# Norm moments one batch further ahead in three stages of a two-layer block

**Profiler page.** How to read it: one execution, slowest core, us unless ns; L and a number is a source line. 1 busy time by engine, 2 the same in 40 slices (tenths; PEclk the granted TensorE clock), 3 DMA queues, 4 the chain that set the end, 5 groups by cost and what they waited for, 6 DMA issues and landing times. The chain is left out here.

```text
span 3870.3 us, 60915 instructions
## 1 busy us (share of the span) xinstructions
PE 3350.1 (87%) x17120; PEld 1831.0 (47%) x17121; DVE 2496.0 (64%) x6032; ACT 1541.9 (40%) x2093; POOL 1302.2 (34%) x1668
## 2 busy tenths in 40 slices
PE   4999997887885999999699799999999653899998
PEld 3666665664552444444355323333333242566665
DVE  2555564885665878787255588888888376344444
ACT  0333322333442555555343246666666421111111
POOL 1354443224553333333365500000000144244444
PEclk7999998998996999999899889999999876999999
DMA  2000000002337333332255732222222375222221
GB/s 86 19 17 17 20 15 11 10 11 78 110 109 142 104 110 104 104 107 80 73 200 190 193 79 84 88 82 81 83 85 63 121 279 207 79 65 65 64 65 46
DMA packets 252796, 343.32 MB, mean 89 GB/s; under 512 B 36258, under 2 KB 214546, under 8 KB 252562
## 3 DMA queue, kind: packets, MB, share of 16 engines
q1 hardware_dynamic: 239826, 302.06, 25.8%
q0 software_dynamic: 9024, 36.86, 2.5%
q10 hardware_dynamic: 3840, 3.15, 0.7%
HBM read 211.66 MB, written 129.74 MB: 88 GB/s over the span
## 5 line engine op out<-in xcount | busy, mean ns | idle before, releaser
L1641 DVE TENSOR_REDUCE full_mx<-full_psS 128x1 f32<-128x512 f32 x1024 | 649.4, 686 | 63.2 <-PE full_psS L1499 60.8
L1597 ACT ACTIVATE full_pT<-full_psT 128x1024 f32<-128x1024 f32 x512 | 496.2, 1021 | 219.4 <-PE full_psT L1521 216.4
L1201 ACT ACTIVATE causal_pT<-causal_psT 128x1024 f32<-128x1024 f32 (+3 forms) x512 | 334.3, 705 | 233.1 <-PE causal_psT L1129 232.5
L1499 PE MATMUL full_psS<-full_ks,full_qs 96*128 96x512 bf16 x1024 | 361.9, 398 | 19.9 <-DMA full_ks<-parts_dram 19.7
L1309 POOL TENSOR_SCALAR_AFFINE_SELECT causal_pT<-causal_pT 128x256 f32<-128x256 f32 x512 | 205.0, 406 | 408.8 <-ACT causal_pT L1201 404.7
L1252 DVE TENSOR_REDUCE causal_mx<-causal_psS 128x1 f32<-128x384 f32 (+1 forms) x512 | 306.1, 620 | 37.4 <-PE causal_psS L1111 34.0
L1107 PE MATMUL causal_psS<-causal_ks,causal_qs 96*128 96x128 bf16 (+3 forms) x1024 | 282.0, 314 | 39.5 <-DMA causal_ks<-parts_dram 20.3
L1521 PE MATMUL full_psT<-full_qs,full_ks 98*128 98x512 bf16 x1024 | 304.2, 382 | 8.0 <-issue 4.2
L1538 PE MATMUL full_psO<-full_pT,full_vp 128*32 128x512 f32 x2048 | 273.6, 606 | 0.2
L1687 POOL TENSOR_TENSOR full_vp<-full_vd,full_one 128x1024 f32<-128x1024 f32 x16 | 30.3, 1892 | 722.2 <-DMA full_vd<-v_dram 722.2
L1499 PEld LDWEIGHTS full_psS<-full_ks,full_qs 96*128 96x128 bf16 x1024 | 94.5, 97 | 337.6 <-DVE full_mx L1641 236.1
(11 more groups left out here) (262 smaller groups left out, 5874.5 us busy)
## 6 DMA issues: line engine op xcount, KB each, us to landing
exp_rt<-rows_dram SPq DMA_DIRECT2D x68, 386.0 KB, 3.0
parts_dram<-rot_parts SPq DMA_DIRECT2D x16, 1536.0 KB, 6.0
causal_qs<-parts_dram SPq DMA_DIRECT2D x384, 64.0 KB, 2.2
parts_dram<-mid_parts SPq DMA_DIRECT2D x16, 1536.0 KB, 5.9
full_qs<-parts_dram SPq DMA_DIRECT2D x384, 64.0 KB, 2.2
causal_ks<-parts_dram SPq DMA_DIRECT2D x360, 64.0 KB, 2.2
full_ks<-parts_dram SPq DMA_DIRECT2D x360, 64.0 KB, 2.2
x_res<-in_x SPq DMA_DIRECT2D x16, 512.0 KB, 4.1
```

The lines of the kernel that those rows point to most:

```text
L1201: nc.scalar.activation(pT[:, u % 2, 2 * pr:2 * pr + 2, first_q(kt):T], psT[:, pr, :, first_q(kt):T], ACT.Exp, scale=HD ** -0.5).then_inc(e ...
L1499: last = nc.tensor.matmul(out, qs[p][0:KS, h, qt * P:(qt + 1) * P], ks[p][0:KS, h, 0:seen(qt)], start=True, stop=not causal)
L1597: nc.scalar.activation(pT[:, u % 2, 2 * pr:2 * pr + 2, first_q(kt):T], psT[:, pr, :, first_q(kt):T], ACT.Exp, scale=HD ** -0.5).then_inc(e ...
L1641: nc.vector.reduce_max(mx[:, qt, h:h + 1], psS[:, bank(b - 1, False, ("S", n)), 0:seen(qt)], axis=AX.X).then_inc(max_done, 1)
```

**Timings so far.**

- median of three runs: 3867.23 us
- the profiled execution's own time: 3872.0 us
- its span: 3870.3 us
- TensorE matmul (PE) busy: 3350.1 us (87%)
- VectorE (DVE) busy: 2496.0 us (64%)
- ScalarE (ACT) busy: 1541.9 us (40%)
- GpSimd (POOL) busy: 1302.2 us (34%)
- mean granted TensorE clock: 0.937 of full speed

**Computes.**

```python
h = _layernorm(x) * (1 + cb) + sb                 # layer 0, second half: "mix"
xk = mu_k * h + (1 - mu_k) * h_prev               # xr likewise with mu_r
x = x + gb * sigmoid(xr @ W_r) * (square(relu(xk @ W_k)) @ W_v)
h = _layernorm(x) * (1 + ca) + sa                 # layer 1: "rotary"
q, k, v = split(h @ w_qkv); q, k = rotate(q), rotate(k)
...                                               # causal attention
x = x + ga * (attn @ w_out)                       # "middle"
src = _layernorm(x) * (1 + cb) + sb
q, k, v = src @ Wq + bq, src @ Wk + bk, src @ Wv + bv
```

**Modification.** All three stages take the moments of a batch one step earlier than before. In mix, ScalarE writes z, as rstd * x + shift, with a shift = -mean * rstd that GpSimd works out. In rotary, z of batch b + 2 is written after the first block of step b and the moments of batch b + 3 follow the third block, with GpSimd's rsqrt at the end of the step. In the middle, attention's transposes, output projection, residual and moments run three batches ahead instead of two, z and both halves of `src` move earlier, and SyncE issues the store of `src` first in its step. The diff, cut to its core:

```diff
-            def norm(b):
-                tile = lambda j: k.x[:, b * J + j, :]
-                ln.moments(nc, dve, tile, b)
-                dve.wait_ge(zT_done, b)
-                ln.apply(nc, dve, z, tile, b).then_inc(z_done, 1)
+            def moments(b):
+                dve.wait_ge(z_done, b)
+                ln.moments(nc, dve, lambda j: k.x[:, b * J + j, :], b)
...
             dve.wait_ge(zero_done, 1)
-            norm(0)
+            for b in range(3):
+                moments(b)
             mix(0)
-            norm(1)
             mix(1)
-            norm(2)
+            moments(3)
             output(0)
-            with dve.Fori(1, B - 2) as b:
+            with dve.Fori(1, B - 3) as b:
                 mix(b + 1)
-                norm(b + 2)
+                moments(b + 3)
                 output(b)
+            mix(B - 2)
+            output(B - 3)
             mix(B - 1)
             output(B - 2)
             output(B - 1)
...
+            def scale_and_shift(b):
+                ln.rsqrt(nc, k, pool, b)
+                nc.gpsimd.tensor_tensor(minus_mean[:], ln.mv[:, :, 0], minus_one[:], ALU.mult).then_inc(mean_done, 1)
+                pool.wait_ge(mean_done, b + 1)
+                pool.wait_ge(ln.rstd_ready, b + 1)
+                nc.gpsimd.tensor_tensor(shift[:], minus_mean[:], ln.rstd[:], ALU.mult).then_inc(shift_done, 1)
+            nc.gpsimd.memset(minus_one[:], -1.0).then_inc(one_set, 1)
+            pool.wait_ge(one_set, 1)
             for b in range(3):
-                ln.rsqrt(nc, k, pool, b)
+                scale_and_shift(b)
             gate_r(0)
             with pool.Fori(1, B - 2) as b:
-                ln.rsqrt(nc, k, pool, b + 2)
+                scale_and_shift(b + 2)
...
+            def normalize(b):
+                act.wait_ge(shift_done, b + 1)
+                act.wait_ge(zT_done, b)
+                for j in range(J):
+                    last = nc.scalar.activation(z[:, j, :], k.x[:, b * J + j, :], ACT.Identity,
+                                                scale=ln.rstd[:, j:j + 1], bias=shift[:, j:j + 1])
+                last.then_inc(z_done, 1)
+            def keys(b):
                 act.wait_ge(k_done, b + 1)
                 act.wait_ge(v_done, b)
                 nc.scalar.activation(kT[:], psK[:], ACT.Relu).then_inc(relu_done, 1)
+            def square(b):
                 act.wait_ge(relu_done, b + 1)
                 nc.scalar.activation(kT[:], kT[:], ACT.Square).then_inc(sq_done, 1)
+            def gate_of(b):
                 act.wait_ge(r_done, b + 1)
                 act.wait_ge(o_done, b)
                 nc.scalar.activation(r[:], psR[:], ACT.Sigmoid).then_inc(sig_done, 1)
+            def step(b, ahead=2):
+                keys(b)
+                if ahead > 0:
+                    modulate(b + 1)
+                square(b)
+                if ahead > 1:
+                    normalize(b + 2)
+                gate_of(b)
...
-                        if not (last and p == 1):
+                        if left > 1:
                             rotate(b + 1, [j])
                         split(b, p, [j])
-                        if j == 0 and not last:
-                            moments(b + 2)
-                        if j == 1 and not last:
+                        if j == 0 and left > 2:
                             normalize(b + 2)
+                        if j == 2 and left > 3:
+                            moments(b + 3)
             for b in range(2):
                 moments(b)
                 normalize(b)
+            moments(2)
             rotate(0, range(J))
...
                             add_rotated(b + 1, 1 - p, [j])
-                        if j == 1 and not last:
-                            ln.rsqrt(nc, k, pool, b + 2)
                         low_parts(b, p, [j])
-            for b in range(2):
+                        if j == J - 1 and left > 3:
+                            ln.rsqrt(nc, k, pool, b + 3)
...
+            def store_source(b, p):
+                sp.wait_ge(src_done, b + 1)
+                sp.dma_start(k.src_dram[b], src[p][:]).then_inc(src_stored[p], 16)
             def store(b, p):
                 sp.wait_ge(vb_done, b + 1)
                 sp.dma_start(k.v_dram[b], v[p][:]).then_inc(v_stored[p], 16)
-                sp.wait_ge(src_done, b + 1)
-                sp.dma_start(k.src_dram[b], src[p][:]).then_inc(src_stored[p], 16)
                 sp.wait_ge(mid_done, NB * b + NB)
                 sp.wait_ge(lo_done, NB * b + NB)
                 sp.dma_start(k.parts_dram[b].rearrange("s n p t -> p s n t"), parts[p][:]).then_inc(parts_stored[p], 16)
...
             with sp.Fori(0, rounds - 2) as i:
                 for p in range(2):
-                    load(2 * i + p + 3, 1 - p)
+                    store_source(2 * i + p + 1, 1 - p)
+                    load(2 * i + p + 4)
+                    load_modulation(2 * i + p + 3, 1 - p)
                     store(2 * i + p, p)
...
                 pe.wait_ge(z_done, b + 1)
-                pe.wait_ge(aT_done, min(b + 1, 2) if isinstance(b, int) else b + 1)
+                pe.wait_ge(aT_done, max(min(b + 2, B), 2) if isinstance(b, int) else b + 2)
                 to_channels(nc, k, psA, z).then_inc(zT_done, 1)
...
                     project_v(b, p)
-                    if not (last and p == 1):
+                    if left > 1:
                         transpose_h(b + 1)
                     project_qk(b, p, [0])
-                    if not last:
-                        transpose_attention(b + 2)
+                    if left > 3:
+                        transpose_attention(b + 3)
                     project_qk(b, p, [1])
-                    if not last:
-                        project_out(b + 2)
+                    if left > 3:
+                        project_out(b + 3)
                     project_qk(b, p, [2, 3])
...
-            def round_(i, last=False):
+            def round_(i, rest=B):
                 for p in range(2):
                     b = 2 * i + p
+                    left = rest - p
                     add_bias(b, i, p)
-                    split(b, p, [0, 1])
-                    if not last:
-                        residual(b + 2)
-                    split(b, p, [2])
-                    if not last:
+                    split(b, p, [0])
+                    if left > 2:
                         normalize(b + 2)
-                    split(b, p, [3])
+                    split(b, p, [1])
+                    if left > 3:
+                        residual(b + 3)
+                    split(b, p, [2, 3])
...
+            residual(2)
...
-            def round_(i, last=False):
+            def round_(i, rest=B):
                 for p in range(2):
                     b = 2 * i + p
-                    low_parts(b, p, [0, 1])
-                    if not last:
-                        ln.rsqrt(nc, k, pool, b + 2)
-                    low_parts(b, p, [2, 3])
-                    if not last:
-                        source(b + 2, i + 1, p)
-            ln.rsqrt(nc, k, pool, 0)
-            source(0, 0, 0)
-            ln.rsqrt(nc, k, pool, 1)
-            source(1, 0, 1)
+                    left = rest - p
+                    low_parts(b, p, [0])
+                    if left > 2:
+                        scale_source(b + 2, i + 1, p)
+                    low_parts(b, p, [1])
+                    if left > 2:
+                        shift_source(b + 2, p)
+                    low_parts(b, p, [2])
+                    if left > 3:
+                        ln.rsqrt(nc, k, pool, b + 3)
```

More of the change, by code:

```diff
@@ L532, in channel_mix_phase @@
         ln = Norm(nc, ctx, "mix_ln")
+        minus_one, minus_mean, shift = sb("minus_one", [P, J]), sb("minus_mean", [P, J]), sb("shift", [P, J])
         psA, psK = ps("psA", [P, CB, T]), ps("psK", [P, CB, T])
@@ L539, in channel_mix_phase @@
         v_done, o_done, x_done = sem("v_done"), sem("o_done"), sem("x_done")
+        one_set, mean_done, shift_done = sem("one_set"), sem("mean_done"), sem("shift_done")
         block = ctx.enter_context(nc.Block())
@@ L675, in modulate @@
                 last.then_inc(hT_done, 1)
-            def activate(b):
+            def normalize(b):
[6 more added lines that the diff above has]
+            def keys(b):
                 act.wait_ge(k_done, b + 1)
@@ L685, in activate @@
                 nc.scalar.activation(r[:], psR[:], ACT.Sigmoid).then_inc(sig_done, 1)
+            def step(b, ahead=2):
[6 more added lines that the diff above has]
+                gate_of(b)
             act.wait_ge(zero_done, 1)
+            normalize(0)
             modulate(0)
[L689 to L694, removed]
+            normalize(1)
+            step(0)
+            with act.Fori(1, B - 2) as b:
+                step(b)
+            step(B - 2, ahead=1)
+            step(B - 1, ahead=0)
 def rotary_qkv_phase(nc, k, d):
@@ L783, in split, with round_ @@
```

(100 more changed lines are left out.)

**After the run.** The kernel now needs 1.5% less time.

The kernel takes 3809.2 us after the change (median of four runs, 3807.24 to 3813.76), against 3867.87 us before beside it: a ratio of 0.9851, 95% interval 0.9834 to 0.9868, 58.7 us less. The profiled execution took 3807.45 us; the spans of the two profiled executions differ by 64.6 us.

What follows compares the result with a forecast made beforehand. The prediction took TensorE, which every step runs through, as the bound, with its waits for z removable. From 3867.2 us it took 89.6 us and added 6 us, giving 3784 us, stated as 3783 us, range 3757 to 3816 us.

Steps and rivals of the forecast that it cites:

- Rotary gains its wait, 47.2 us, and loses 6 us to the moments ahead of the last rotation: Rotary stage: TensorE's 47.2 us of waits for z go; moments delaying the last rotation cost 0.4 us for 15 steps, 6 us.
- little clock: Rotary stage, granted clock 0.90: a small clock gain for TensorE beyond the removed waits, given no size in the sum.
- Mix gains 20.8 us: Mix stage: TensorE's waits for z go, 20.8 us, all but the single 18.0 us wait taken to be at the start.
- The middle gains 21.6 us, and longer prologues and emptier last steps cancel: Middle stage: TensorE's 21.6 us of waits for z go; across the change, longer prologues and emptier last steps about cancel.
- Nothing outside the three stages moves: Rest of the kernel: unstated assumption; the sum has no term for stages other than rotary, mix and middle.
- The way to the slower side, less clock for a steadier TensorE: Three changed stages: clock falls from 0.90 to 0.75, adding 142 us, ending near 3925 us; chance of slower 0.06.

**Why the prediction was right on the direction, and where it missed.**

The kernel became 58.7 us faster, 3809.2 us, inside the range of 3757 to 3816 us that was forecast but 26 us above the likeliest time, 3783 us. The main cause is the one argued: TensorE had stopped once a step for the normalized tile z, because moments, the power -1/2 and z stood in one step, and with moments a batch earlier it no longer does. In the rotary stage, which gained most (59.4 us), its wait for z fell from 47.2 us to 2.3 us. Of the 26 us above, 23.6 us are a slower full attention, a stage that the change does not touch. With only the full attention's loop put back on its old place among the instruction blocks, the whole change came to 3785.8 us, 2.8 us from the forecast. That closeness is luck: the rotary stage gained 18.2 us and mix 7.2 us more than was counted, and the middle 24.8 us less.

- *Rotary gains its wait, 47.2 us, and loses 6 us to the moments ahead of the last rotation.* Both happened, but two sizes were off. The stage fell by 59.4 us, a step from about 18.3 to 14.0 us: 36.0 us less idle time of TensorE, and 23.4 us less for the same matmuls. These 23.4 us are the "little clock" that the sum put at nothing. Before, the granted clock fell to its half behind two of three of TensorE's stops of some 3.2 us (transposes at 1.96 us in place of 1.04 us) and stayed up behind the third (1.09 us behind a stop of 3.24 us); in the stage as a whole it rose from 0.88 to 0.94. The wait for the last rotation rose from 0.9 to 11.0 us, 0.7 us a step, where 6 us were allowed.
- *Mix gains 20.8 us.* It gained 28.0 us: a step fell from 13.50 to 11.22 us, and a start longer by some 4 us took a part of that back. In a step TensorE is rid of 1.5 us of idle time for z, 0.3 us for ScalarE's kT and about 0.5 us of busy time (11.7 to 11.2 us), at clock 1.00 before and after. With early moments and z left on VectorE a step took 11.60 us, so the readiness of rstd makes most of the gain, and the move to ScalarE 0.4 us a step, as it takes VectorE from 126.5 to 93.1 us of 130 and leaves TensorE alone the limit. One z tile takes ScalarE 0.59 us, not the 0.38 us taken from another instruction of that size; it stays off the path.
- *The middle gains 21.6 us, and longer prologues and emptier last steps cancel.* This step failed. The stage went from 320.6 to 323.8 us. Its waits for z did go, but TensorE now waits about 0.6 us a step for VectorE's `rest` (14.0 us in all, 5.8 us of it once), so that 13 steps gained 11.0 us in place of 18.7 us (13 of the 15 waits for z). The start, up to the first v, takes 50.6 instead of 38.0 us: the third batch of attention is loaded, transposed and projected serially, ahead of the first v in TensorE's program, although that v's input lay ready 12.6 us before its projection began. In the whole stage TensorE's clock went from 0.95 to 0.93 and the same matmuls took 5.2 us longer. The end does not pay this back. There the last two steps take 31.1 us where 29.5 us stood, since SyncE holds the stores of two finished batches behind the store of the last modulated input; with those stores put first the last two steps take 23.7 us and the stage 316.0 us. With the whole old middle the kernel takes 3781.5 us instead of 3785.8 us, so the change of this stage as it stands is worth nothing that can be told.
- *Nothing outside the three stages moves.* Assumed without being said, and wrong by 23.6 us. The change puts 143 instructions more ahead of the full attention's loop on VectorE. In its new place the loop's instructions were fetched again in every turn; VectorE stopped 3.0 us five times, and TensorE's clock fell behind each stop: of the 23.6 us, 14.6 us are idle time of TensorE and 9.0 us longer matmuls. Moving the loop back with 113 idle instructions gave 3785.8 us, and pushing the loop of the kernel before by 15 idle instructions made that one slower, 3895.3 us against 3870.7 us.
- *The way to the slower side, less clock for a steadier TensorE.* In the rotary stage it went the other way: a stretch of 100 us rose from clock 0.90 to full clock as the stops left.

Still open is which rule picks the blocks that stay: loops 0, 128 and 256 instructions behind the old place were not fetched again, loops 15 and 143 behind it in every turn, and no other places were tried. In the rotary stage z and the moments moved together, and no run separates them. Whether the first projection of the middle, put ahead of the third batch, saves its 12.6 us was not tried.

**What to carry to other kernels.**

A wait for a small norm chain is worth its idle time and the slow clock that can follow it, and taking the moments one step ahead removes both. Running a stage further ahead is paid at its two ends: count the extra serial batch of the prologue, see what finished work stands behind it in program order, and look at the order of the stores in the last steps, where a store that waits for the newest result holds finished ones. When a stage that was not touched changes its time, look at the instruction queues' packets before looking for contention: a few idle instructions can move a loop.

**What the runs showed of the hardware.**

A 128x256 tile that ScalarE scaled and shifted by a value per partition, out of SBUF, took 0.59 us (four in a row 2.07 us); a plain copy of that size out of PSUM took 0.38 us. No run here tells whether the operands or the memory make the difference.
